# Attention and experts on one core: keys projected ahead of values, first statistics ahead of the weights' halves, new written orders

**Profiler page.** One profiled execution on the slowest core, in us unless ns is written; L12 is line 12 of the kernel. 1 busy time (PEld: TensorE's weight loads), 2 busy tenths in 40 slices (PEclk: granted clock), 3 DMA queues, 4 the chain that ended last, 5 costly groups with the idle time before them and its releaser, 6 DMA issues. The chain is left out here.

```text
span 1781.4 us, 22227 instructions
## 1 busy us (share of the span) xinstructions
PE 1517.1 (85%) x6686; PEld 957.5 (54%) x6687; DVE 837.7 (47%) x1748; ACT 771.5 (43%) x2028; POOL 536.2 (30%) x724
## 2 busy tenths in 40 slices
PE   2477998989898898988797999997999999999930
PEld 2354564656565565654465888884545444544510
DVE  3365577665667766765546352221222222222218
ACT  2266776775677677767533111111212211212205
POOL 0111232321323232231211037302434344444426
PEclk9688897988989798987799999998999999999975
DMA  3444454553546355354334458624676766666549
GB/s 130 54 72 67 79 121 106 104 129 73 137 102 126 102 110 123 69 130 102 137 142 173 136 118 145 112 93 96 143 206 187 189 151 172 149 142 122 93 61 361
DMA packets 115884, 225.61 MB, mean 127 GB/s; under 512 B 26661, under 2 KB 52854, under 8 KB 111160
## 3 DMA queue, kind: packets, MB, share of 16 engines
q1 hardware_dynamic: 96024, 182.70, 40.6%
q0 software_dynamic: 19744, 41.50, 12.7%
HBM read 219.28 MB, written 71.97 MB: 163 GB/s over the span
## 5 line engine op out<-in xcount | busy, mean ns | idle before, releaser
L2057 PE MATMUL bank<-ring,xg 128*128 x632 | 286.8, 597 | 0.7 <-issue 0.2
L1378 DVE TENSOR_REDUCE mr<-bank 128x1 f32<-128x512 f32 (+3 forms) x352 | 213.8, 632 | 138.7 <-PE bank L1925 137.4
L1147 ACT ACTIVATE bank<-bank,mr 128x384 f32<-128x384 f32 (+3 forms) x512 | 255.4, 502 | 41.8 <-DVE mr L1378 41.6
L1164 ACT ACTIVATE P<-bank 128x512 f32<-128x512 f32 x320 | 186.5, 599 | 136.5 <-PE bank L1939 132.3
L1923 PE MATMUL bank<-Ks,Qs 96*128 96x384 f32 (+3 forms) x512 | 177.9, 416 | 75.1 <-DMA Qs<-st 53.6
L1827 POOL DMA_INDIRECT z_scratch<-wst,pl x79 | 125.0, 1582 | 277.0 <-DMA z_scratch<-wst,pl 249.7
L1758 POOL TENSOR_SCALAR_AFFINE_SELECT P<-P 128x256 f32<-128x256 f32 (+1 forms) x192 | 93.2, 491 | 327.6 <-ACT P L1164 326.0
L1859 PE MATMUL bank<-xt,ws 128*128 128x512 f32 x768 | 181.4, 392 | 0.0
L2057 PEld LDWEIGHTS bank<-ring,xg 128*128 128x128 f32 x632 | 114.4, 191 | 118.1 <-issue 117.8
L1923 PEld LDWEIGHTS bank<-Ks,Qs 96*128 96x128 f32 x512 | 102.7, 219 | 133.6 <-DMA Qs<-st 57.2
L1939 PE MATMUL bank<-Qs,Ks 98*128 98x512 f32 x320 | 157.5, 514 | 19.1 <-ACT P L1164 8.7
(11 more groups left out here) (225 smaller groups left out, 2325.6 us busy)
## 6 DMA issues: line engine op xcount, KB each, us to landing
ring<-in_w SPq DMA_DIRECT2D x79, 1024.0 KB
ring<-in_w SPq DMA_DIRECT2D x79, 512.0 KB
Qs<-st SPq DMA_DIRECT2D x192, 128.0 KB, 4.6
xt<-xt_scratch SPq DMA_DIRECT2D x32, 512.0 KB, 6.9
xt_scratch<-xt SPq DMA_DIRECT2D x30, 512.0 KB, 4.9
z_scratch<-wst SPq DMA_DIRECT2D x33, 256.0 KB, 2.6
xin<-in_x SPq DMA_DIRECT2D x8, 1024.0 KB, 5.5
rd<-rt_scratch SPq DMA_DIRECT2D x64, 128.0 KB, 2.5
```

The source lines that it names most:

```text
L1147: m = e.activation(ps[:, o * k:o * k + k], ps[:, o * k:o * k + k], ACT.Exp, scale=-1.0, bias=mr[:, G % 2, c:c + 1], accum_out=se[:, G % 2, ...
L1164: e.activation(Pt[:, p, :], bank[PA.bank[step]][:, :], ACT.Exp, scale=-1.0).then_inc(s_exp, 1)
L1378: e.tensor_reduce(mr[:, G % 2, 0:16].rearrange("p (h i) -> p h i", i=4)[:, h:h + n, i:i + 1], bank[PA.bank["max", b, p, j]][:, 0:n * k].re ...
L2057: e.matmul(ps[:, :].rearrange("p (o n) -> p o n", o=1), xg[:, q, 128 * k:128 * k + 128], ring[:, bass.ds(reg[n], 1), 512 * k:512 * k + 512 ...
```

**Old kernel.**

| what | us |
|---|---|
| median of 3 runs | 1776.34 |
| the profiled execution | 1783.1 |
| its span in the trace | 1781.4 |
| TensorE busy in the span | 1517.1 (85%) |
| TensorE busy, 0 to 75 us (windows summed) | 22.85 |
| TensorE busy, 130 to 830 us (windows summed) | 619.53 (88.5%) |
| VectorE and ScalarE busy, 130 to 830 us | 467.0 and 492.8 |
| waits of TensorE listed from 75 to 905 us, other than for the transfers Qs<-st | 79.1 |
| median of the 8 loads of x, issue to landing | 5.5 |

**Reference program.**

```python
def attention(x):                       # x [8, 512, 512], 16 query heads, 4 key heads of 32
    q, k, v = x @ Wq.T + bq, x @ Wk.T + bk, x @ Wv.T + bv
    q, k = apply_rope(heads(q)), apply_rope(heads(k))
    att = where(causal, einsum('bhgqd,bhkd->bhgqk', q, k) / sqrt(32), -inf)
    y = einsum('bhgqk,bhkd->bhgqd', softmax(att), v)
    return merge_heads(y) @ Wo.T + bo

def ffn(x):                             # 16 routed experts, 2 of them per token, and 2 shared ones
    top_p, top_i = top_k(sigmoid(x @ wa), 2)
    combine = one_hot(top_i) weighted by top_p / sum(top_p)
    expert = lambda x: (gelu(x @ g + gb) * (x @ w1 + b1)) @ w2 + b2
    return x + sum_of_shared(expert, x) + sum_of_routed(expert, x, combine)

x = x + layernorm(attention(layernorm(x)))
x = x + layernorm(ffn(layernorm(x)))
```

**Patch.** In the first row's setup, the cutting of the weights into halves leaves the head of the ScalarE and VectorE programs and becomes steps of the plan (`halves`), placed among the steps of row 0 by the strings `OPEN` and `NEXT`; the loads of the weights are issued in the order keys, queries, values. The -1 fill of two rows of `Ks` moves from VectorE to GpSimd. Values leave the thread of the keys and form one of their own (`vals`, letter v), advanced by the string. The rotated keys of row 0 are staged in a part of the tile `P` (`st0`) instead of `st`. All strings are written anew, and `EIGHTH`, `LAST` and `CLOSE` too. In the second plan the spreads are written 2.5 to a turn in place of 1.25. Waits are moved to the steps that now need them.

```diff
@@ -113,19 +113,30 @@
     return kc >= 2 * qh
 
 
...
-
-
 NEARLY = 7
...
+
+
+OPEN = ("rrrrrrrrrrrrrrrrrrkrrkrhhrrhhrkhrrhkkkkkkkkkrrkrkhk")
+NEXT = ("kmmmmkkmmkkmmkmkmmmmmkkmmkkkmkkkmkmkmmkkmmmmkkmkmmmmkmkkmmkmmkmkkmkkkkmmk")
...
+
+
+def merge(turns, drain, threads):
+
+    for c in turns:
+        if c in threads:
+            next(threads[c], None)
+    live = [threads[c] for c in drain if c in threads]
+    while live:
+        live = [g for g in live if next(g, "over") != "over"]
 
 
 def plan_attention():
@@ -183,28 +194,30 @@
 
     def keys(b):
 
+        yield from claim("k", b, 0, name=("k", b))
+        for k in range(1, 4):
+            yield
+            P.bank[P.add("k", b, k)] = P.bank["k", b, 0]
+        yield
+        P.add("kr1", b)
+        yield
+        P.add("kr2", b)
+        freed("k", b, 0)
+        yield
+        P.add("ksplit", b)
+        yield
+        P.add("kmove", b)
+        yield
+
+    def vals(b):
+
         yield from claim("v", b, 0, name=("v", b))
         for i in range(1, 4):
             yield
             P.bank[P.add("v", b, i)] = P.bank["v", b, 0]
         yield
-        yield from claim("k", b, 0, name=("k", b))
-        for k in range(1, 4):
-            yield
-            if k == 1:
-                P.add("vev", b)
-                freed("v", b, 0)
-            P.bank[P.add("k", b, k)] = P.bank["k", b, 0]
-        yield
-        yield
-        P.add("kr1", b)
-        yield
-        P.add("kr2", b)
-        freed("k", b, 0)
-        yield
-        P.add("ksplit", b)
-        yield
-        P.add("kmove", b)
+        P.add("vev", b)
+        freed("v", b, 0)
         yield
 
     def proj(b, c):
@@ -379,9 +392,9 @@
             P.add("ch", b, n)
             yield
 
-    def rest():
-        for j in range(3):
-            P.add("late", j)
+    def halves(*names):
+        for name in names:
+            P.add("halves", name)
             yield
 
     def early():
@@ -416,21 +429,11 @@
                 P.add("xtload", n // 4 + 1)
                 yield
 
-    W = (0.9,)
-    interleave((chain(rows(0), keys(0), proj(0, 0)), 1))
+    merge(OPEN, "rhkv", {"r": rows(0), "h": halves("wk", "wq", "wv", "bv"), "k": chain(keys(0), proj(0, 0)), "v": vals(0)})
     P.add("qmove", 0, 0, 0)
     P.add("qmove", 0, 0, 1)
-    interleave((maxima(0, 0), 1), (chain(rest(), proj(0, 1), move(0, 1, 0), rows(1)), W[0]))
+    merge(NEXT, "mkh", {"m": maxima(0, 0), "k": chain(proj(0, 1), move(0, 1, 0), rows(1)), "h": halves("wo", "wa", "bo")})
     tails = weights = None
-
-    def merge(turns, drain, threads):
-        for c in turns:
-            if c in threads:
-                next(threads[c], None)
-        live = [threads[c] for c in drain if c in threads]
-        while live:
-            live = [g for g in live if next(g, "over") != "over"]
-
     for b in range(B):
         if b:
             tails = tail(b - 1)
@@ -439,12 +442,13 @@
         threads = {"h": heads(b, 0), "m": maxima(b, 1)}
         if more:
             threads["k"] = chain(keys(b + 1), proj(b + 1, 0), move(b + 1, 0, 0))
+            threads["v"] = vals(b + 1)
         else:
             tails, weights = chain(tails, tail(b)), early()
             threads["k"] = weights
         if tails is not None:
             threads["t"] = tails
-        merge(FIRST if more else EIGHTH, "hmk" if more else "hm", threads)
+        merge(FIRST if more else EIGHTH, "hmkv" if more else "hm", threads)
         threads = {"h": heads(b, 1)}
         if more:
             P.add("qmove", b + 1, 0, 1)
@@ -508,7 +512,7 @@
 
     route = router()
     next(route)
-    interleave((route, 1), (shared(), 1), (spread(), 1.25))
+    interleave((route, 1), (shared(), 1), (spread(), 2.5))
     GU, TR, OU = Banks(0, 3), Banks(3, 2), Banks(5, 3)
     for banks in (GU, TR, OU):
         banks.had = ["shared"] * banks.n
...
@@ -837,12 +841,18 @@
 
             return n // 4, n % 4 // 2, n % 2
 
-        wload_of = {"wv": (1, lambda h: wv_s[:, h, :, :].rearrange("p a b -> p (a b)")),
-                    "wk": (2, lambda h: wk_s[:, h, :, :].rearrange("p a b -> p (a b)")),
-                    "wq": (3, lambda h: wq_s[:, h, :, :].rearrange("p a b -> p (a b)")),
+        wload_of = {"wv": (3, lambda h: wv_s[:, h, :, :].rearrange("p a b -> p (a b)")),
+                    "wk": (1, lambda h: wk_s[:, h, :, :].rearrange("p a b -> p (a b)")),
+                    "wq": (2, lambda h: wq_s[:, h, :, :].rearrange("p a b -> p (a b)")),
                     "wo": (4, lambda h: wo_s[:, h, :, :].rearrange("p a b -> p (a b)")),
                     "wa": (5, lambda h: wa_s[:, h, :, :].rearrange("p a b -> p (a b)"))}
         pf = Pt[:, :, :].rearrange("p a b -> p (a b)")
+        st0 = Pt[0:64, 4:8, :].bitcast(F32R)
+
+        def st_of(what, b):
+
+            return st0 if what == "k" and b == 0 else st
+
         staged = {"wv": pf[:, 0:512], "wk": pf[:, 512:1024], "wq": flat[:, 0:2048], "wo": flat[:, 2048:4096], "wa": pf[:, 1024:1024 + 4 * E]}
         bv_a, bv_q, bo_a, bo_q = (flat[0:2, c:c + n] for c, n in ((4096, 128), (4224, 128), (4352, 512), (4864, 512)))
         row_ = yn[0:2, 2, 1, 1:3, :].rearrange("p a b -> p (a b)")
@@ -880,7 +890,7 @@
             e.dma_start(xin[:, :, :], x[0].rearrange("(i p) d -> p i d", p=128)).then_inc(d_x, 16)
             for dst, src in ((bq_s[:, :], bq), (bk_s[:, :], bk), (cs[:, :, :], trig), (ck[:, :, :], trigk)):
                 e.dma_start(dst, src).then_inc(ld[0], 16)
-            for name, src in (("wv", wv), ("wk", wk), ("wq", wq)):
+            for name, src in (("wk", wk), ("wq", wq), ("wv", wv)):
                 e.dma_start(staged[name], src).then_inc(ld[wload_of[name][0]], 16)
             e.dma_start(bv_a, bv).then_inc(ld[6], 16)
             for name, src in (("wo", wo), ("wa", wa)):
...
@@ -1097,10 +1108,6 @@
                 w.wait_ge(act_ld, before + 2 if before else 5)
                 e.activation(dst[0:1, :], row[0:1, :], ACT.Copy).then_inc(act_ld, 1)
 
-            for name in ("wv", "wk", "wq"):
-                split_hi(name)
-            bias(bv_s, bv_a, bv_q, 128, ld[6], 0, SPLITS["bv"][1])
-
             for step in PA.steps:
                 kind, a = step[0], step[1:]
                 if kind == "xnorm":
...
@@ -1126,14 +1134,14 @@
                     r = 3 * b + (1 if kind == "ksplit" else 2 + a[1])
                     o = slice(0, 64 if kind == "ksplit" else 128)
                     w.wait_ge(rope, r)
-                    if r > 1:
-                        if kind == "ksplit":
+                    if kind == "ksplit":
+                        if b:
                             q_moved(w, b, 1)
-                        elif a[1] == 0:
-                            w.wait_ge(d_k[b % 2], 96 * (b // 2 + 1))
-                        else:
-                            q_moved(w, b + 1, 0)
-                    e.activation(st[o, 0:2, :], rp[o, :, :], ACT.Copy).then_inc(st_hi, 1)
+                    elif a[1]:
+                        q_moved(w, b + 1, 0)
+                    elif b:
+                        w.wait_ge(d_k[b % 2], 96 * (b // 2 + 1))
+                    e.activation(st_of(kind[0], b)[o, 0:2, :], rp[o, :, :], ACT.Copy).then_inc(st_hi, 1)
                 elif kind == "mexp":
                     b, p, j = a
                     g_, h, n, i = MAX_TILES[j]
...
@@ -1289,18 +1297,12 @@
                 w.wait_ge(act_ld, hi)
                 e.tensor_tensor(dst(1), staged[name], dst(0), ALU.subtract).then_inc(dve_ld, 1)
 
-            split_lo("wv", 1)
-            split_lo("wk", 2)
-            split_lo("wq", 3)
-            w.wait_ge(act_ld, 4)
-            e.tensor_tensor(bv_q, bv_a, row_[:, 0:128], ALU.subtract).then_inc(dve_ld, 1)
             e.memset(bv_s[:, :].bitcast(F32), 0.0).then_inc(pad_dve, 1)
             e.memset(bo_s[:, :].bitcast(F32), 0.0).then_inc(pad_dve, 1)
             e.memset(mr[:, :, :], 1.0).then_inc(pad_dve, 1)
             e.memset(lg[:, :, :], 0.0).then_inc(pad_dve, 1)
             e.memset(ones[:, :].bitcast(F32), 1.0).then_inc(dve_const, 1)
-            e.memset(Ks[96:98, :, :, :].bitcast(F32), -1.0).then_inc(dve_const, 1)
-            w.wait_ge(dve_const, 2)
+            w.wait_ge(dve_const, 1)
             w.wait_ge(pad_dve, 3)
 
             def rope_first(pa, ra, ba, tab_, n, waits_for):
...
@@ -1726,6 +1729,9 @@
             w.wait_ge(pool_own, chain.n)
             e.affine_select(out=idb[:, :], in_=idb[:, :], compare_op=ALU.not_equal, fill=1.0, base=0, pattern=[[-1, 128]],
                             channel_multiplier=1).then_inc(pool_const, 1)
+            w.wait_ge(pool_const, 6)
+            e.memset(Ks[96:98, :, :, :].bitcast(F32), -1.0).then_inc(pool_const, 1)
+            w.wait_ge(pool_const, 7)
 
             for step in PA.steps:
                 kind, a = step[0], step[1:]
...
@@ -1894,6 +1899,9 @@
                 elif kind == "k":
                     b, k = a
                     if k == 0:
+                        w.wait_ge(xT_lo, 4 * b + 4)
```

(61 more changed lines are left out.)

**Predicted.** The kernel was taken as one long chain of engines, with TensorE mostly waiting in the first 69 us. Gains of 28 + 8 + 4 = 40 us from about 1776 gave 1736 us, between 1714 and 1758 us 8 times in 10.

**Effect.** The edit saved 3.2% of the run time.

The changed kernel takes 1723.84 us, the median of 10 runs (1714.80 to 1734.39), against 1784.13 us of the kernel before, 10 runs too (1774.38 to 1788.38). The ratio is 0.9675, with a 95% interval of 0.9645 to 0.9706: it is 58 us faster (0.0325 of 1784.13). The profiled execution took 1724.53 us, its span is 1722.8 us, and the granted clock of TensorE is nearly the same in the mean (0.910 after, 0.906 before).

A forecast was written before the change was run, and what follows sets the result against it.

The forecast's parts named there:

- The start: First row's serial start: first query transfer leaves near 41 us in place of 68.79, 28 us gained, all on the path.
- The pause ahead of the routed experts: Behind the shared experts: TensorE's 10.14 us wait for the first gathered rows shrinks to some 2 us, 8 us gained.
- The new written orders of the rows: Eight rows of attention, TensorE 88% busy, about 30 us of query waits behind the first: a small gain, 4 us.
- The strongest way to a slower kernel: Attention: new order doubles TensorE's some 79 us of waits other than for queries, giving about 1819 us; slower had chance 0.04.

**Why the prediction was right, and where its sum was off.**

The forecast was 1736 us, between 1714 and 1758, and faster with a chance of 0.90. The kernel takes 1723.84 us. The range and the sign held; the sum of 40 us fell short of the measured 58, and of its three terms one was much too small. The forecast time is nearer than that, 12 us off, because it was counted from 1776.34 us, the median of three runs, and ten runs of the kernel before gave 1784.13. By the ratios, the 58 us are 25 for the start, 25 for the written orders of the rows and 8 for the denser spreads; these three are taken from kernels that differ by one part each, so by the ratios they add up to the whole by construction.

**The start, forecast at 28 us.** Right. The change lets the first row's statistics, keys and queries start without waiting for the weights' halves, the values and the keys' transfer. The statistics were to begin near 7 us and began at 6.37. The first query transfer was to leave near 41 us in place of 68.79 and left at 39.03. With the changed start alone, and the old order and spreads behind it, the kernel took 1755.91 us, ratio 0.9861 (0.9807 to 0.9915), or 25 us less by the ratio and 27 by the medians.

**The pause ahead of the routed experts, forecast at 8 us.** Right. TensorE's pause of 10.14 us until the first gathered rows land shrank to three of together 1.6 us, and from the end of the last shared product to the first routed one it is 2.9 us in place of 12.0. With the old spreads put back in the changed kernel the pause was 10.05 us again and the time 1735.08 us, 8 us more by the ratios; the intervals of the two overlap.

**The new written orders of the rows, forecast at 4 us.** These are the strings of letters that set the order of steps on all engines. This is the term that was mis-sized. Taking the changed start alone (0.9861) and the changed kernel with the old spreads (0.9720), the orders are worth 25 us by the ratios, 21 by the medians and 18 by the spans of the two traces (1750.4 and 1732.5). Of these 18 us, 7.5 lie ahead of the end of row 0, 7.9 in rows 1 to 6 and 2.5 behind them; what made the 7.5 was not isolated. The prediction had the row at hand: about 30 us of waits for query transfers behind the first one. It gave them no mechanism and so no price.

The mechanism in rows 1 to 6 is one wait a row. The transfer of the second half of a row's queries takes 8.8 us from its first issue to the tile that needs it (261.77 to 270.56 us in the trace of the kernel before). That tile is the seventh of the row maxima, the first with 384 keys. The old order had too little work written ahead of it, and TensorE stood for 3.7 to 5.4 us in each of seven rows. In the new order the tile comes 10.1 us behind the issue of the transfer (231.34 to 241.40 us), and there is no stop.

The program lets this transfer go once the preceding row's value products of the same heads are done, but in the trace before these end at 250.70 us. The transfer is issued 11 us later, behind others that are written ahead of it in SyncE's list. The last of these is the load of `rd`, which had to wait until `rt_scratch` was written:

```profile
258.05 0.52 SPq L946 DMA_DIRECT2D rt_scratch<-rT  x1
260.93 0.79 SPq L955 DMA_DIRECT2D rd<-rt_scratch  x2
261.77 3.84 SPq L931 DMA_DIRECT2D Qs<-st  x6
```

The load of `rd` stands right ahead of it in the changed kernel too (230.51 us). So the wait might also be shortened from the transfer's side; no run tried it.

That this wait limited the rows of the old order is shown by one letter. In the kernel before, moving the one letter that writes this tile seven places later, and nothing else, cut the listed waits for query transfers in six rows from 22.9 to 3.2 us and the time to 1747.36 us, ratio 0.9786 (0.9754 to 0.9819): 38 us by the ratio, more than all that the new orders gain. The test from the other side is weaker. In the changed kernel, writing this tile five places earlier brought 5.9 us of that wait back and 9.1 us of time in the same six rows, but its time of 1732.41 us, ratio 0.9749 (0.9697 to 0.9801), is not clear of the changed kernel's.

A microsecond of this wait cost more than itself. Between the old order with the new start and the old order with the letter moved, the six rows differ by 28.9 us (601.33 and 572.47) and the wait by 18.6 us, a ratio of 1.55; in the weaker pair it is 9.1 us for 5.9. Each is a pair of single traces, so the factor is rough. Part of the extra lies in the clock: of the 28.9 us, 6.9 are busy time of TensorE (536.6 and 529.8), and the granted clock, 1.00 ahead of the stops, was 0.51 to 0.75 in the 6 us behind them in the kernel before. The Trainium skill, "TensorE: Matmul & The Clock Gate", section "HAM oscillation — how this bites in real kernels", describes a loop whose waits for transfers put the clock back to half rate, so that the matmuls behind each wait run slow; the trace agrees, with 0.55 behind one stop of 4 us and 1.00 at the same place where the stop was covered.

**What was taken back.** The changed kernel's rows take 98.8 us, while the old order with the one letter moved takes 95.4. So the new orders cover the wait and bring others. Against the changed start alone, the listed waits of TensorE for query transfers in the six rows fell from 21.8 us to none, and its other listed waits rose from 41.3 to 54.7 us. The difference, 8.4 us, is what the six rows gained (601.33 and 592.96); TensorE's busy time (536.6 and 537.4) and granted clock (0.91 in both) hardly moved.

One cost that is seen is that of keys ahead of values. Where this alone was done to the old order, the kernel took 1830.02 us in place of 1755.91, because the cut of the next row's keys into halves stood 6.55 us on ScalarE for a staging tile that the last query transfer was still reading, and TensorE stood 6.18 us behind it. In the changed kernel ScalarE waits there too, 28.6 us in six rows, but TensorE's longest wait for ScalarE's work on `P` is 3.4 us there, so most of it is hidden. How much of the difference between 98.8 and 95.4 us a row comes from this wait was not isolated: the old order with the new start, the denser spreads and the one letter moved was not run. With values ahead of keys under the new strings the time was 1765.27 us, with still other waits. So keys ahead of values goes with the gain in the start, where their staging tile is their own, and in the later rows no run shows it to be a gain by itself.

**The strongest way to a slower kernel,** that the new order doubles TensorE's other waits, did not come, though its direction did: in the six rows TensorE's listed waits other than those for queries rose by a third, from 40.7 us before to 54.7 us.

**What to carry to other kernels.**

Where engines run one written list of steps, go through the waits that recur once a period, find for each the step that releases it, what stands ahead of its transfer in the issuing queue, and the first step that needs it, and count the work written between; here one letter moved seven places was worth 38 us. Price such a wait above its own length where the trace shows TensorE's clock lower behind it, and count the waits that a new order brings as well as those that it covers. And a step moved ahead also claims its staging tile earlier: ask which transfer still reads that tile, because an engine that works in order hands the wait on to all that stands behind it.

**What the runs showed of the hardware.**

In the kernel before, the granted clock stood at its lower level (1.2 GHz, 0.50) for 17 us, from 409 to 426 us, while TensorE was busy all 17.00 us, and the row took 108.4 us where its neighbours took 99.8 and 102.1. From 395 to 409 us the clock was 0.99 and TensorE busy 10.85 of 14 us; its longest pause there, 1.59 us, ended at 407.03. What made the clock fall there was not found. From 130 to 200 us the mean clock was 0.79, and from 200 to 700 us it was 0.85 to 0.93 in each 100 us.

The fill of two partitions by 4096 elements took 3.51 us on GpSimd and 3.47 us on VectorE. On GpSimd it ended at 6.50 us, and GpSimd then stood idle until 9.83 us, so moving it there delayed nothing.
